# Small fp32 groups of TensorE behind the product with the values, and other places for logits, values and the gate's steps

## The edit

The nine fp32 groups that stood between the two halves of the scores now stand behind `pv`, and `maxima_to_rows` comes after them. ScalarE and VectorE take all four exponentials or maxima of a step before the group's result. The logits move from (3, 1) to (3, 0), the transposes of x1 from (3, 1) to (2, 3), the values of the batch two ahead from (2, 1) to (3, 2); VectorE's gate steps and statistics move to other places between the maxima.

```diff
--- before.py
+++ after.py
@@ -64,8 +64,9 @@
 B2 = B1 + FC
 WCOLS = B2 + D
 
-GATE_AT = {(3, 1, 3): (0,), (3, 2, 0): (1,), (3, 2, 1): (2,), (3, 2, 2): (3,), (3, 2, 3): (4,), (3, 3, 0): (5,),
-           (3, 3, 2): (6,)}
+GATE_AT = {(3, 1, 0): (0,), (3, 1, 2): (1,), (3, 2, 0): (2,), (3, 2, 1): (3,), (3, 2, 2): (4,), (3, 2, 3): (5,),
+           (3, 3, 1): (6,)}
+
 
 
 
@@ -74,10 +75,11 @@
 TOKENS_AT = {(0, 1): 0, (0, 2): 1}
 CHANNELS_AT = (0, 3)
 PROJECT_AT = (1, 1)
-STATS_AT = {(1, 1, 3): 0, (1, 2, 1): 1, (1, 2, 3): 2, (1, 3, 1): 3}
-X1_AT = (3, 1)
+STATS_AT = {(1, 2, 1): 0, (1, 2, 3): 1, (1, 3, 1): 2, (1, 3, 3): 3}
+X1_AT = (2, 3)
+LOGITS_AT = (3, 0)
 RANKS_AT = (3, 3)
-INPUT_AT, Q_AT, K_AT, V_AT = (1, 2), (1, 3), (2, 0), (2, 1)
+INPUT_AT, Q_AT, K_AT, V_AT = (1, 2), (1, 3), (2, 0), (3, 2)
 HIS_AT, MIDS_AT = (2, 2), (3, 0)
 ROWS_AT = 1
 FAR = 1 << 20
@@ -96,14 +98,13 @@
 
     for b, s, at in steps_of_run():
         kc = at[1]
-        yield from (("exp", s, GRP * kc), ("exp", s, GRP * kc + 1))
+        yield from (("exp", s, GRP * kc + i) for i in range(GRP))
         if b > 0 and at == CHANNELS_AT:
             yield "channels", b - 1
         if b > 0 and at == X1_AT:
             yield "x1", b - 1
         if b < B - 2 and at in (INPUT_AT, Q_AT, K_AT, V_AT):
             yield {INPUT_AT: "input", Q_AT: "q", K_AT: "k", V_AT: "v"}[at], b
-        yield from (("exp", s, GRP * kc + 2), ("exp", s, GRP * kc + 3))
         if kc == ROWS_AT and s + 1 < UNITS:
             yield "rows", s + 1
 
@@ -113,14 +114,12 @@
     for b, s, at in steps_of_run():
         kc = at[1]
         if s + 2 < UNITS:
-            yield from (("max", s + 2, GRP * kc), ("max", s + 2, GRP * kc + 1))
+            yield from (("max", s + 2, GRP * kc + i) for i in range(GRP))
         if b > 0 and at in TOKENS_AT:
             yield "tokens", b - 1, TOKENS_AT[at]
         if b > 0 and at == PROJECT_AT:
             yield "project", b - 1
-        if s + 2 < UNITS:
-            yield from (("max", s + 2, GRP * kc + 2), ("max", s + 2, GRP * kc + 3))
-        if b > 0 and at == X1_AT:
+        if b > 0 and at == LOGITS_AT:
             yield "logits", b - 1
         if b > 0 and at == RANKS_AT:
             yield "ranks", b - 1
@@ -946,13 +945,13 @@
                     return
                 if (g, kc, i) == (0, 0, 0) and b > 1:
                     gate(b - 2, 7)
-                if (g, kc) == PROJECT_AT and i == 1:
+                if (g, kc) == PROJECT_AT and i == GRP - 1:
                     dve.wait_ge(sm["token_ok"], b)
                     dve.wait_ge(sm["later_zb"], b if not last else b - 1)
                     residual(b - 1)
                 if (g, kc, i) in STATS_AT:
                     y_stats(b - 1, STATS_AT[g, kc, i], y_sb)
-                if (g, kc) in TOKENS_AT and i == 1:
+                if (g, kc) in TOKENS_AT and i == GRP - 1:
                     half = TOKENS_AT[g, kc]
                     dve.wait_ge(sm["max_used"], MAXES * (s + 2) + 4 * kc + i + 1)
                     row_sums(b - 1, half)
@@ -1246,6 +1245,8 @@
                             copy_pv(s // 2 - 1)
                         exps(s, kc, 0)
                         exps(s, kc, 1)
+                        exps(s, kc, 2)
+                        exps(s, kc, 3)
                         if not first:
                             if (g, kc) == CHANNELS_AT:
                                 copy_oT(b - 1)
@@ -1260,8 +1261,6 @@
                                 later_copy(b, 1, first)
                             if (g, kc) == V_AT:
                                 later_values(b)
-                        exps(s, kc, 2)
-                        exps(s, kc, 3)
                         if kc == ROWS_AT and s + 1 < UNITS:
                             act.wait_ge(mrow_in[g], MROWS * (b + 1))
                             copy_mrow(s + 1)
@@ -1510,7 +1509,7 @@
                                     wv_sb[:, :], start=True, stop=True)
                 last.then_inc(sm["later_v"], 1)
 
-            def before_pv(b, at, first, later):
+            def small(b, at, first, later):
 
                 if not first:
                     if at in TOKENS_AT:
@@ -1521,6 +1520,10 @@
                         project(b - 1)
                     if at == X1_AT:
                         x1_transposes(b - 1)
+                    if at == LOGITS_AT:
+                        gate_logits(b - 1)
+                    if at == RANKS_AT:
+                        expert_ranks(b - 1)
                 if later:
                     if at == INPUT_AT:
                         later_transposes(b)
@@ -1530,16 +1533,9 @@
                         later_qk(b, 1)
                     if at == V_AT:
                         later_v(b)
-
-            def after_pv(b, at, first):
-
                 s = NG * b + at[0]
                 if at[1] == ROWS_AT and s + 1 < UNITS:
                     maxima_to_rows(s + 1)
-                if not first and at == X1_AT:
-                    gate_logits(b - 1)
-                if not first and at == RANKS_AT:
-                    expert_ranks(b - 1)
 
             def slots(b, first, last, later):
                 for g in range(NG):
@@ -1551,7 +1547,6 @@
                         ahead(s + 2, 4 * kc)
                         scores(s, kc, 0)
                         ahead(s + 2, 4 * kc + 1)
-                        before_pv(b, (g, kc), first, later)
                         ahead(s + 2, 4 * kc + 2)
                         scores(s, kc, 1)
                         ahead(s + 2, 4 * kc + 3)
@@ -1559,7 +1554,7 @@
                             pv(s, g, kc - 1)
                         elif not (first and g == 0):
                             pv(s - 1, (g - 1) % NG, QB - 1)
-                        after_pv(b, (g, kc), first)
+                        small(b, (g, kc), first, later)
 
             for v in range(2):
                 pe.wait_ge(loaded[v], LOAD)
```

## What the kernel has to compute

```python
zn = (z - mu) / jnp.sqrt(var + 1e-05) * ln_w + ln_b
qkv = (zn @ W_qkv + b_qkv).reshape(b, n, 3, H, DH)
attn = softmax(jnp.einsum('bhqd,bhkd->bhqk', q, k) * scale, axis=-1)
msa = jnp.einsum('bhqk,bhkd->bhqd', attn, v)
x = layernorm(z + z + msa_cat @ W_proj + b_proj)
logits = xf @ gate_w + gate_b             # xf: x as (4096, 128)
pb = softmax(logits); sel = (expert of the largest pb)
out = pb * sel * (gelu(xf @ w1e + b1e) @ w2e + b2e)
return layernorm(x + out)
```

## The kernel as it stood

| what | value |
|---|---|
| time, median of 3 runs | 564.95 us (564.66 to 565.18) |
| the profiled execution, own time | 565.14 us |
| its span | 563.3 us |
| TensorE matmul (PE) busy | 493.2 us, 88% |
| VectorE (DVE) busy | 432.1 us, 77% |
| ScalarE (ACT) busy | 394.0 us, 70% |
| GpSimd (POOL) busy | 264.0 us, 47% |
| chain that ended last | PE 74%, DVE 11%, POOL 4%, issue 4%, DMA 3%, ACT 2% |
| 110 to 460 us (most of attention): PE, DVE, ACT busy | 329.12, 285.12, 266.78 us of 350 |

### One profiled run, no edit

The page is one execution under the profiler, slowest core; times in us unless marked ns, Lnnn a source line. Parts: engine busy times, 40 slices in busy tenths (PEclk is TensorE's granted clock), DMA queues, the critical chain, the costliest instruction groups (busy, mean ns, idle before and its releaser), DMA issues.

```text
span 563.3 us, 11759 instructions
## 1 busy us (share of the span) xinstructions
PE 493.2 (88%) x3737; PEld 219.1 (39%) x3738; DVE 432.1 (77%) x1013; ACT 394.0 (70%) x879; POOL 264.0 (47%) x537
## 2 busy tenths in 40 slices
PE   6448999999999999999999999999999419999940
PEld 5202222333333333323333333323322319999940
DVE  5399999978988898899789888998951445677640
ACT  3306798788779778877887797787787107888750
POOL 2543325238426562853665272350431441577774
PEclk9858999999999999999999999999999759999985
DMA  5744215613623542264253215211000021221200
GB/s 152 213 148 137 73 53 170 160 38 115 207 59 93 184 129 48 78 199 105 65 174 110 68 41 188 77 48 63 26 2 3 19 76 44 59 61 52 61 31 14
DMA packets 51954, 51.36 MB, mean 91 GB/s; under 512 B 8398, under 2 KB 40625, under 8 KB 51900
## 3 DMA queue, kind: packets, MB, share of 16 engines
q1 hardware_dynamic: 48908, 45.93, 28.3%
q0 software_dynamic: 2272, 4.24, 2.1%
q10 hardware_dynamic: 720, 0.53, 0.3%
HBM read 28.64 MB, written 22.00 MB: 90 GB/s over the span
## 4 chain that ended last, share of the span: by engine, by line
PE 74%; DVE 11%; POOL 4%; issue 4%; DMA 3%; ACT 2%; SPq 0%; ACTq 0%; POOLq 0%; DVEq 0%
PE ps L1402 21%; PE ps L1367 14%; PE ps L1382 9%; PE ps L1392 8%; DVE negm L850 6%; PE ps L1616 5%; PE ps L1625 4%; PE ps L1503 2%; DVE negm L856 2%; PE ps L1423 2%; PE ps L1472 2%; PE ps L1444 1%; POOL out L749 1%; PE ps L1509 1%; DMA out<-oT,out_number 1%
## 5 line engine op out<-in xcount | busy, mean ns | idle before, releaser
L850 DVE TENSOR_REDUCE negm<-ps 128x1 f32<-128x512 f32 x480 | 305.4, 682 | 26.9 <-PE ps L1367 24.7
L1177 ACT ACTIVATE probs<-ps 128x512 f32<-128x512 f32 x512 | 271.9, 604 | 67.8 <-PE ps L1392 67.7
L1367 PE MATMUL ps<-ks,qs 64*128 64x512 bf16 x512 | 186.2, 398 | 20.3 <-DVE negm L856 7.4
L1382 PE MATMUL ps<-qs,ks 64*128 64x512 bf16 x512 | 153.2, 383 | 0.0
L1392 PE MATMUL ps<-q_low,k_low 64*128 64x512 bf16 x512 | 149.6, 379 | 0.0
L1402 PE MATMUL ps<-probs,vs 128*32 128x512 f32 x1024 | 136.4, 605 | 0.2 <-ACT probs L1177 0.2
L1367 PEld LDWEIGHTS ps<-ks,qs 64*128 64x128 bf16 x512 | 46.4, 94 | 145.3 <-DVE negm L850 81.8
L642 POOL CAST negm_p<-negm 128x16 bf16<-128x16 f32 x32 | 6.3, 196 | 118.2 <-DVE negm L850 108.8
L1392 PEld LDWEIGHTS ps<-q_low,k_low 64*128 64x128 bf16 x512 | 46.8, 95 | 27.9 <-issue 0.8
L1297 ACT ACTIVATE rest<-ps,probs 128x128 f32<-128x128 f32 x156 | 44.6, 376 | 13.6 <-PE ps L1616 13.4
L749 POOL DMA_INDIRECT out<-oT,out_number x36 | 37.1, 1032 | 15.3 <-issue 11.0
(11 more groups left out here) (180 smaller groups left out, 562.0 us busy)
## 6 DMA issues: line engine op xcount, KB each, us to landing
qs<-q_rows SPq DMA_DIRECT2D x63, 128.0 KB
ks<-k_rows SPq DMA_DIRECT2D x63, 128.0 KB
q_rows<-parts SPq DMA_DIRECT2D x14, 384.0 KB, 3.0
k_rows<-parts SPq DMA_DIRECT2D x14, 384.0 KB, 4.0
w_sb<-w SPq DMA_DIRECT2D x16, 256.0 KB, 3.3
probs<-routed SPq DMA_DIRECT2D x39, 65.0 KB, 1.8
x_sb<-z SPq DMA_DIRECT2D x8, 256.0 KB, 5.4
q_rows<-parts SPq DMA_DIRECT2D x7, 256.0 KB, 3.6
```

Source lines behind the costliest of these rows:

```text
L850: V.tensor_reduce(negm[:, v % 2, i % 2, i // (2 * QB), i // 2 % QB:i // 2 % QB + 1], ps[:, dve_bank("max", v, i), :], AX.X, ALU.max, negat ...
L1177: A.activation(probs[:, GRP * (kc % 2) + head, :], ps[:, act_bank("exp", s, i), :], ACT.Exp, scale=SCALE)\
L1367: T.matmul(ps[:, bank, :], qs[r, g, j, P * qb:P * (qb + 1)], ks[r, g, j, :], start=True, stop=True).then_inc(sm["max_ok"], 1)
L1382: T.matmul(ps[:, act_bank("exp", s, i), :], ks[r, g, j, keys], qs[r, g, j, :], start=True, stop=False)
```

## Measured

Change in run time: +1.3%.

| what | before | after |
|---|---|---|
| time, median | 564.86 us (4 runs) | 572.82 us (571.73 to 573.43, 4 runs) |
| ratio, 95% interval | | 1.013 (1.0106 to 1.0154) |
| the profiled execution, own time and span | 565.14, 563.3 us | 572.98, 571.2 us |
| PE, DVE, ACT, POOL busy | 493.2, 432.1, 394.0, 264.0 us | 496.9, 428.7, 391.0, 264.3 us |
| one batch in the middle of the run | 50.45 us | 51.30 us |

The change makes the kernel 8.0 us slower. A batch's length is the distance from the `pv` before the ranks of one batch to that of the next, from the timeline of PE, as the mean of three (192.06 to 343.41 us before, 196.07 to 349.97 us after).

A forecast was written before the change was run, and what follows sets the result against it. TensorE was taken to set the time (chain of waits 74% PE), VectorE close behind. 7 us of cost against 4 us of gain gave 3 us more, drawn in to 2 us: 567 us, between 560.5 and 571.5 us.

The forecast's parts named there:

- The cost on VectorE: Maxima waiting behind groups in the shared banks: 0.35 us more in each of two steps behind the tokens' group, 0.25 behind projection.
- The saving: On TensorE, values and a group side by side save 0.07 us each: nine groups 0.6 us a batch, 4 us in 6.5 batches.
- joining the two halves of the bf16 products: In TensorE's steps with a moved group: both halves take about 1.5 us, 1.49 us without a group, so joining saves nothing.
- The strongest other side: Values and group side by side save all 0.15 us of ends: 1.35 us a batch, about 560 us; chance of faster 0.34.
- the ends of a group: TensorE time around a group's columns: held 1.06 us for 0.85 us of columns, 0.2 us of ends, later called 0.15 us.
- Logits: At their new place they stand as the ranks, which hold TensorE 0.53 us; less the crowding they cause now, 0.2 us cost.
- drawn in from 3 to 2 us: Whole-run net loss of 3 us reduced to 2 us, as VectorE's slack in steps with a group may take some.
- the prediction's own loss of 7 us: Gross cost over the run: 1.15 us in a batch from VectorE's waits and the logits, before the 4 us of gain.

## Review

### Why the prediction was wrong

The change cost 8.0 us (572.82 against 564.86 us). The prediction had the direction and the place of the loss, but 567 us and no more than 571.5 us.

- **The main cause.** TensorE's maximum products and the groups whose result VectorE takes share three PSUM banks in a fixed order, so each product needs the bank of the one three places earlier. With the group behind `pv` (the product with the values), the next step's third product needs the group's bank about 0.65 us after the group's end. VectorE reads that bank until 1.0 us after it (309.7 to 310.66), and only then takes the step's first maximum, whose bank the fourth product needs. The steps of the two tokens' groups (transposes that bring the attention's output back to tokens) together became 0.72 us longer in each middle batch, of 0.85 us net. Taking only VectorE's reciprocals (0.4 us of reading that bank) out of the changed kernel gave these 0.72 us back in each of six batches, 4.2 us in all. Moving only the tokens', channels' and projection's groups in the kernel before, with VectorE's statistics, cost 5.8 us; moving only the four groups of the batch two ahead 1.1 us; taking only the new places, with x1 behind `pv`, 1.0 us. The three add up to 7.9 us.
- **The cost on VectorE** was predicted as 0.35 us for each tokens' step and 0.25 us for the projection; 0.36 and 0.19 us were measured. This part was right.
- **The saving was the step that failed.** The prediction took 0.07 us for each of nine groups, 0.6 us a batch and 4 us in all, for fp32 products that stand side by side. It was 0: `pv` took 0.99 us and q or k 1.06 us whether together or apart, and moving the four groups of the batch two ahead alone left the batch at 50.46 against 50.45 us. That joining the two halves of the bf16 products saves nothing was said, and held (1.49 to 1.56 us joined, 1.50 us in halves). The strongest other side, 1.35 us a batch from the same source, had no ground in a row: no row before the change showed two such groups side by side. It also took the ends of a group as 0.15 us, where the prediction's own figures (1.06 less 0.85 us) give 0.21 us.
- **Logits.** Predicted was 0.5 us of new wait, as the ranks have, less the crowding of VectorE that the logits cause at their old place, 0.2 us net. The wait was 0.54 us: VectorE reading the logits' bank one maximum earlier took 2.8 us from the changed kernel. The steps without a group became 0.53 us shorter, so together nearly nothing, but 0.39 us of that is not the logits' doing. The step in front of the ranks falls from 2.88 to 2.49 us only where the values' group stands before it; in batch 6, which has none, it stays at 2.89 us. The new places with only x1 behind `pv` left the batch at 50.40 us.
- **Left out of the sum.** It was a middle batch multiplied by 6.5, then drawn in from 3 to 2 us with no row behind it. Batch 0 lost 1.0 us: there the steps without a group take 2.78 and 3.17 us instead of 2.49 us, VectorE being busy for 37.6 us of 39, and the groups had stood in time in which TensorE had to wait anyway. Moving four groups behind `pv` cost 0.5 us there, and so did the values' new place. Batch 6 lost 1.6 us, 0.39 us of it in the step in front of the ranks. And 1.3 us of the profiled difference lies in the start, where TensorE ran at 1.2 GHz for 3.4 us in this execution and at 2.4 GHz in the one before, with the same products; no other changed kernel's profile starts as late. How much of that is in the median of the four executions is not known.

Counted with the measured saving of 0 and not drawn in, the prediction's own loss of 7 us gives 572 us, inside 1 us of the result. That this sum comes so close is in part luck: it has 1.15 us for a middle batch where 0.85 us was measured, and what it has too much there stands for the losses in batches 0 and 6 and at the start, which it did not have. The sum failed at the saving and at the drawing in.

### What to carry to other kernels

Where products share banks in a fixed order, what a product costs is not only its time on TensorE but how many products later its bank is wanted again, and how much the reading engine has in front of it: put a group whose result takes long to read where the reader has just caught up and TensorE has long work to follow. Two small jobs in a row on the limiting engine save only what a row shows of gaps between them; if no row shows them side by side, count zero. And a group that stands where another engine sets the pace is partly free, so moving it elsewhere costs time: 0.5 us for the values' group of 1.09 us in batch 0. Before two traces are subtracted, compare the granted clock of their starts.

### What the runs showed of the hardware

- An fp32 group takes the same time on TensorE next to another fp32 product as between bf16 products: 1.05 to 1.06 us for 128x512 against full weights, 1.09 us for four of 128x128, 0.59 us for four transposes.
- From the start of a maximum product to the start of the one that needs its bank there were 1.17 to 1.25 us even with VectorE idle before it (281.31 to 282.49; 306.81 to 308.06 in the timeline before), of which the reduction is 0.69 us; with three banks this sets the fourth product of a step and makes the whole run of bf16 products 1.49 to 1.56 us.
- The product's row named a ScalarE exponential as what ended the wait in the logits' step (0.45 us), and it was VectorE's reading of a bank, which the row of the product's weight load named (0.94 us): read both rows, and prove the name by a run.
- The same four fp32 products of 128x512 took 1.98 us at a granted clock of 1.00 and 3.50 us at 0.50.
